# One kernel of four residual blocks on eight cores: the order of weight splits, a value fold, a unit of scores and a modulation

## The chip, the cores and the metric

The kernel runs on the 8 NeuronCores of one Trainium2 chip. Each core takes 4 of the 32 sequences (256 tokens, two tiles of 128) and runs the same program on them, with no exchange between cores. The time is that of the slowest core, in microseconds on the device. The engines of a core are TensorE (PE in the profile), VectorE (DVE), ScalarE (ACT), GpSimd (POOL), and SyncE (SP), whose queue here only issues transfers.

## The reference, cut to what matters

```python
x = x + xattn0(layernorm(x), ctx)      # 16 heads, 4 key heads of 128, rms norm, rope, causal, keys of ctx ahead of those of x
x = x + ffn0(layernorm(x))             # sum over 8 factors of x @ factor, / sqrt(8), + bias
x = x + xattn1(layernorm(x), ctx, tok) # compressed queries and keys, 16 heads, rope part, a window of 9 keys by token number
x = x + ffn1(layernorm(x))

def ffn1(x):                           # the part that most of the change is about
    attn = attention(rmsnorm(x, ln1), Wq, Wk, Wv, Wo)      # 16 heads of 16, causal
    mod = 0.1 * tanh(attn @ A)                             # A: 256 x 16, the adapter
    h = rmsnorm(x, ln2)
    gate = silu(h @ W_in.T + mod * (h @ A) @ B)            # B: 16 x 1024
    return x + (gate * (h @ W_up.T)) @ W_down.T
```

The input x is 32 sequences of 64 tokens of 256 columns, in float32, as are all weights.

## The kernel before

Each engine has its own instruction list, written out by hand as a list of calls; inside a call the waits on semaphores stand ahead of the instructions. An engine works strictly along its list, so the order of the calls is the schedule. TensorE's list makes products and transposes into eight banks of PSUM, ACT copies most of them out and makes exponents, DVE makes maxima, sums, reciprocals, layer norms and ropes, POOL makes powers, the normalising of probabilities and rope sums.

The attention of the three kinds is cut into 16 units: 0 to 7 for the first block, 8 to 11 for the third, 12 to 15 for the fourth, where tile 0 has units 12 and 13 and tile 1 has 14 and 15. A unit v passes these calls: scores (`scores2` or `scores3`, TensorE), `max1(v)` (DVE: maximum L985, subtraction L988), `exp1(v)` (ACT), `invert1(v)` (DVE: sum L994, reciprocal L996), `normalize(v)` (POOL, L373), `transpose_probs(v)` (TensorE, L1349), `probs_out(v)` (ACT, L611), `attend2` or `attend3` (TensorE). Scores need the one bank `s_ps` to be free, that is the subtraction of the unit before.

Large products are made as three products of parts: a weight or activation is split into a high part (a rounded copy, made by ACT) and a low part (the difference, made by POOL or DVE), and `matmul3` adds high by low, low by high, high by high (L113 to L115). So each weight of the last block passes a copy on ACT and a subtraction on POOL: `gate_weights(0..3)` on ACT and `gate_weights(0..7)` on POOL for W_up and W_in, `down_high` and `down_low` for W_down, `wb_high` (ACT) and `wb_low` (DVE) for the adapter's rows B. These calls are dealt out by hand among the others. `norm_weights(c)` (POOL) scales the query and key weights of the last block by its first norm.

The value weights are folded ahead of the last block: `fold_g` multiplies Wo by A, `spread_g` (DVE) lays the result out by heads, `fold_u` (TensorE, eight products) multiplies Wv by that into `n_ps`, and `fold_u_out` (ACT, two copies) writes `wu`, of which `values3` makes the values. `n_ps` is also the bank of the transposed tiles (`transpose_x`), `qT_ps` that of the transposed queries of the third block (`transpose_q2(0..7)`, copied out by `queries2T` on ACT). The queries of that block come from `queries2(i)`; `nope(i)` (ACT) copies one part out, `rope2(i)` (DVE) and `rope_add2(i)` (POOL) rotate the other; `scores2(w)` needs the copies of two `queries2T`.

In the last block `up(m)` and `gate(m)` are products for tile m // 2 and half m % 2 of the 1024 columns. `modulate(m)` adds the adapter's term to the gate's bank and needs `modulation(t)` of its tile (DVE, four operations L1080 to L1085 with waits between them, since each reads what one before wrote). `gate_tanh`, `gated`, `act_high`, `act_low`, `transpose_act` and `down` end the block.

Of the kernel before, what the change touches and what calls it, by code (L numbers as in the profile page):

```python
# [21 lines left out]
P = 128  # L22
D = 256
CK = D // P
# [93 lines left out]
def program(nc, dram):  # L118
    with ExitStack() as ctx:
# [208 lines left out]
        def _(pool):  # L328
# [12 lines left out]
            def rstd_of(layer, t):  # L341
                if layer == 0:
                    pool.wait_ge(s["halves_done"], 1)
                pool.wait_ge(of("var_done", t), layer + 1)
                pool.tensor_tensor(rstd[:, t:t + 1], var[:, t:t + 1], minus_half[:, 0:1], ALU.pow).then_inc(of("rstd_done", t), 1)
# [24 lines left out]
            def normalize(v, blocks):  # L370
                pool.wait_ge(s["inv_done"], v + 1)
                p = prob[:, v % 2].rearrange("p (b k) -> p b k", b=blocks)
                pool.tensor_tensor(p, p, along(s_inv[:, v % 2, 0:blocks], 2, 512 // blocks), ALU.mult).then_inc(s["pn_done"], 1)  # L373
# [8 lines left out]
            def add_bias(t):  # L382

                pool.wait_ge(of("xn_done", t), 2)
                pool.wait_ge(s["seg_in"], 32)
                pool.tensor_tensor(xres[:, t], xres[:, t], bias[:], ALU.add).then_inc(of("bias_done", t), 1)
# [5 lines left out]
            def rope_add2(i):  # L392
                heads = slice(4 * (i % 2), 4 * (i % 2) + 4)
                pool.wait_ge(s["rope2_done"], i + 1)
                if i >= 2:
                    pool.wait_ge(s["tr2_ready"], i - 1)
                pool.tensor_tensor(qf[:, heads, KC:], q2c[:, heads], q2s[:, heads], ALU.add).then_inc(s["add2_done"], 1)  # L397

            def clear_b():

                pool.wait_ge(s["mod_in"], 16)
                pool.memset(wb[:], 0.0).then_inc(s["wmul_done"], 1)

            def norm_weights(c):

                pool.wait_ge(s["mod_in"], 16)
                pool.wait_ge(s["late_in"], 3 * 16)
                pool.tensor_tensor(wa_s[:, c], wa[:, c], along(ln12[:, 1, c], 1, RA), ALU.mult)
                pool.tensor_tensor(wqk_s[:, :, c], wqk[:, :, c], along(along(ln12[:, 0, c], 1, 2), 2, D), ALU.mult
                                   ).then_inc(s["wmul_done"], 1)  # L410

            def gate_weights(k):

                row, cols = (k // 2 + CK) % (2 * CK), slice(k % 2 * FH, (k % 2 + 1) * FH)
                pool.wait_ge(s["wghi_done"], k // 2 + 1)
                pool.tensor_tensor(wg_lo[:, row, cols], wg_raw[:, row, cols], wg_hi[:, row, cols].bitcast(F32), ALU.subtract  # L416
                                   ).then_inc(s["wglo_done"], 1)
# [5 lines left out]
            def add_y(t):  # L423
                pool.wait_ge(of("xn_done", t), 4)
                pool.tensor_tensor(xres[:, t], xres[:, t], xn[:, t], ALU.add).then_inc(of("y_added", t), 1)
# [43 lines left out]
            normalize(7, 4)  # L469
            rstd_of(2, 0)  # L470
            clear_b()
            rope_add2(0)
            rope_add2(1)
            norm_weights(0)
            gate_weights(0)
            rope_add2(2)
            gate_weights(1)
            norm_weights(1)
            rstd_of(1, 1)
            rope_add2(3)  # L480
            gate_weights(2)
            add_bias(1)
            gate_weights(3)
            normalize(8, 8)
            rstd_of(2, 1)
            gate_weights(4)
            normalize(9, 8)
            gate_weights(5)
            rope_add2(4)
            rope_add2(5)  # L490
            rope_add2(6)
            gate_weights(6)
            rstd_of(3, 0)
            rrms_of(0)
            rope_add2(7)
            add_y(0)
            gate_weights(7)
            normalize(10, 8)
            normalize(11, 8)
            down_low(0)  # L500
            normalize(12, 8)
# [11 lines left out]
        def _(act):  # L513
# [154 lines left out]
            def nope(i):  # L668

                b = i % 2  # L670
                act.wait_ge(s["q2_ready"], i + 1)
                if i >= 2:
                    act.wait_ge(s["tr2_ready"], i - 1)
                act.activation(qf[:, 4 * b:4 * b + 4, 0:KC], q_ps[b].rearrange("p (h n) -> p h n", n=P)[:, :, 0:KC], ACT.Copy
                               ).then_inc(s["nope_done"], 1)

            def queries2T(i):
                w, b = i // 2, i % 2
                act.wait_ge(s["tr2_ready"], i + 1)

                act.wait_ge(s["s_ready"], U1 + max(w - 1, 0))
                act.activation(q2T[:, w % 2, 4 * b:4 * b + 4].rearrange("p h t -> p (h t)"), qT_ps[:], ACT.Copy).then_inc(s["q2t_done"], 1)
# [3 lines left out]
                act.activation(g_sb[:], n_ps[:, 0:CK * RA].rearrange("p (c r) -> p c r", c=CK), ACT.Copy).then_inc(s["gfold_done"], 1)  # L686

            def fold_u_out():
                act.wait_ge(s["job_ready"], 11)
                act.wait_ge(s["late_in"], 3 * 16)  # L690
                for c in range(CK):
                    last = act.activation(wu[:, c], n_ps[:, c * D:(c + 1) * D], ACT.Copy, scale=ln12[:, 0, c:c + 1])
                last.then_inc(s["wu_done"], 1)

            def queries3(t):
# [27 lines left out]
            def gate_weights(k):  # L723
                row = (k + CK) % (2 * CK)
                act.wait_ge(s["wg_in"], 32)
                act.activation(wg_hi[:, row], wg_raw[:, row], ACT.Copy).then_inc(s["wghi_done"], 1)
# [97 lines left out]
            attention0_out(7)  # L824
            nope(2)
            queries2T(0)
            fold_u_out()
            queries2T(1)
            gate_weights(1)
            nope(3)  # L830
            queries2T(2)
            gate_weights(2)
            x_high(1, 1)
            exp1(8)
            queries2T(3)
            gate_weights(3)
            probs_out(8)
            exp1(9)
            x_high(2, 1)
            attention_out(8)  # L840
            compressed_high(1)
            nope(4)
            probs_out(9)
            nope(5)
# [19 lines left out]
            down_high(1)  # L864
            probs_out(12)
            exp1(13)
            up_out(0)
            probs_out(13)
            down_high(2)
# [2 lines left out]
            down_high(3)  # L872
            queries3(1)
            ha_out(1)
            wb_high()
            u_out(1)
            tanh(0)
            exp1(14)
# [14 lines left out]
        def _(dve):  # L893
# [339 lines left out]
            mean_square(1)  # L1233
            norm_x(3, 1)
            rms_rows(1)
            x_low(3, 1)
            keys3(1)
            wb_low()
            modulation(0)
            max1(14)  # L1240
            invert1(14)
            max1(15)
            invert1(15)
            gated(0)
# [12 lines left out]
        def _(pe):  # L1257
# [53 lines left out]
            def transpose_x(layer, t):  # L1311

                if layer == 0:
                    pe.wait_ge(s["ident_in"], 16)
                if layer == 1:
                    pe.wait_ge(s["wn_done"] if t == 0 else s["wu_done"], 4 if t == 0 else 1)
                if layer == 3:
                    pe.wait_ge(of("qclo_done", 1) if t == 0 else of("ha_done", 0), 1)
                pe.wait_ge(of("xn_done", t) if layer < 3 else of("yh_done", t), layer + 1 if layer < 3 else 1)
                src = xn if layer < 3 else yh  # L1320
                for c in range(CK):
                    last = pe.transpose(x_bank(layer, t)[:, c * P:(c + 1) * P], src[:, t, c * P:(c + 1) * P], ident[:])
                last.then_inc(of("xT_ready", t), 1)
# [107 lines left out]
                        last = pe.matmul(n_ps[:, c * RA:(c + 1) * RA], wof[:, i, c * P:(c + 1) * P], wa[:, i], start=i == 0, stop=i == CK - 1)  # L1431
                last.then_inc(s["job_ready"], 1)

            def fold_u():
                pe.wait_ge(s["gx_done"], 1)

                for c in range(CK):
                    for i in range(CK):
                        last = pe.matmul(n_ps[:, c * D + i * P:c * D + (i + 1) * P], wv[:, i, c * P:(c + 1) * P],
                                         gx[:, i].rearrange("p h r -> p (h r)"), start=True, stop=True)  # L1440
                last.then_inc(s["job_ready"], 1)

            def ffn0(t):
# [27 lines left out]
            def transpose_q2(i):  # L1471
                pe.wait_ge(s["nope_done"], i + 1)
                pe.wait_ge(s["add2_done"], i + 1)
                if i:
                    pe.wait_ge(s["q2t_done"], i)
                else:
                    pe.wait_ge(s["qt_done"], NC)
                for h in range(4):
                    last = pe.transpose(qT_ps[:, h * P:(h + 1) * P], qf[:, 4 * (i % 2) + h], ident[:])
                last.then_inc(s["tr2_ready"], 1)  # L1480
# [248 lines left out]
            attend0(7)  # L1729
            queries2(2)  # L1730
            transpose_q2(0)
            fold_u()
            project_out0(7)
            transpose_q2(1)
            queries2(3)
# [3 lines left out]
            transpose_q2(3)  # L1739
            ffn0(1)  # L1740
            scores2(1)
            transpose_probs(8)
            attend2(0)
            transpose_x(2, 1)
            compress(1)
# [36 lines left out]
            attend3(1)  # L1782
            scores3(2)
            up(2)
            gate(1)
            scores3(3)
            transpose_probs(14)
            modulate(0)
            modulate(1)
# [98 lines left out]
```

## Time and profile before

| | |
|---|---|
| median of 3 runs | 176.54 us (176.07 to 176.76) |
| the profiled execution | 176.11 us |
| its span on the slowest core (7) | 174.1 us |
| spans of the 8 cores | 172.7 to 174.1 us |
| TensorE busy | 154.4 us (89%), 1072 products and transposes |
| VectorE, ScalarE, GpSimd busy | 98.9, 97.6, 88.4 us |
| transfers | 19.02 MB, nearly all before 92 us |

The span goes from the first to the last instruction of a core; the rest of the time lies around it. Times of rows are counted from the span's start. Products are pipelined, and their ends in the profile are modelled, so that the start of the next one tells more than the end of one.

### The profile page before, as it was taken

The numbers are of one execution on the slowest core, as the hardware profiler recorded it, in microseconds if no ns is written. First come the engines' busy times: TensorE is split into PE (matmuls) and PEld (weight loads), VectorE is DVE, ScalarE is ACT, GpSimd is POOL, SyncE is SP. The second block draws the span as 40 slices with busy tenths as digits, with TensorE's granted clock in tenths as the row PEclk, the third lists the DMA queues.
The fourth block names the chain that finished last, engine by engine and source line by source line (L and its number), as shares of the span: only waits on it lengthen the run. The fifth ranks groups of instructions, "written<-read, shape, count | busy, mean of one in ns | idle before, by whom it ended". The sixth has DMA issues, their size and how long they took to land. (4 is left out here: it accounts for less than half of the span.)

```text
span 174.1 us, 3220 instructions; the slowest of 8 cores (172.7 to 174.1 us)
## 1 busy us (share of the span) xinstructions
PE 154.4 (89%) x1072; PEld 114.4 (66%) x1072; DVE 98.9 (57%) x224; ACT 97.6 (56%) x309; POOL 88.4 (51%) x96
## 2 busy tenths in 40 slices
PE   0495999889998999999899977998999989979993
PEld 0232444566786778998688655777777776666893
DVE  1534268895799465233435676359545723777670
ACT  2323767898686775586336565355764368253320
POOL 1244273659689667966309997368252830060000
PEclk9999999999999999999999999999999999978999
DMA  7799998099814203399580000000000000000000
GB/s 159 233 304 325 304 351 195 16 362 324 282 45 126 60 2 108 101 258 297 168 252 9 4 2 0 0 6 0 4 0 0 4 0 0 4 0 0 0 32 32
DMA packets 5615, 19.02 MB, mean 109 GB/s; under 512 B 1040, under 2 KB 1744, under 8 KB 4832
## 3 DMA queue, kind: packets, MB, share of 16 engines
q1 hardware_dynamic: 5456, 18.76, 35.7%
q8 instruction: 9, 0.15, 0.3%
q10 hardware_dynamic: 144, 0.07, 0.1%
q14 instruction: 6, 0.05, 0.1%
HBM read 18.56 MB, written 0.26 MB: 108 GB/s over the span
## 5 line engine op out<-in xcount | busy, mean ns | idle before, releaser
L373 POOL TENSOR_TENSOR prob<-prob,s_inv 128x512 f32<-128x512 f32 x16 | 17.0, 1065 | 23.5 <-DVE s_inv L996 19.6
L352 POOL TENSOR_TENSOR rs<-ms,minus_half 128x4 f32<-128x4 f32 x12 | 13.4, 1117 | 11.9 <-DVE ms L939 11.7
L562 ACT ACTIVATE sq<-q_ps 128x128 f32<-128x128 f32 x48 | 12.6, 281 | 6.8 <-PE q_ps L1267 3.3
L611 ACT ACTIVATE probT<-t_ps 128x512 f32<-128x512 f32 x16 | 9.5, 596 | 12.2 <-PE t_ps L1349 12.1
L1375 PE MATMUL out_ps<-wo,att 128*128 128x256 f32 x64 | 15.2, 381 | 0.0
L360 POOL TENSOR_TENSOR qr<-qc,qs 128x512 f32<-128x512 f32 x10 | 12.7, 1266 | 4.8 <-DVE qs L963 4.8
L1375 PEld LDWEIGHTS out_ps<-wo,att 128*128 128x128 f32 x64 | 11.5, 190 | 1.6 <-issue 0.4
L598 ACT ACTIVATE prob<-s_ps,s_bias 128x128 f32<-128x128 f32 x32 | 11.3, 376 | 1.2 <-DVE s_bias L971 1.1
L397 POOL TENSOR_TENSOR qf<-qc,qs 128x256 f32<-128x256 f32 x8 | 6.0, 752 | 10.8 <-DVE qs L1054 10.8
L952 DVE TENSOR_TENSOR qn<-q_ps,rs 128x512 f32<-128x512 f32 x12 | 8.2, 687 | 5.7 <-POOL rs L352 4.7
L1349 PE MATMUL t_ps<-ident,prob 128*128 128x128 f32 x64 | 9.9, 277 | 1.6 <-POOL prob L373 1.6
L562 ACT ACTIVATION_READ_ACCUMULATOR sq<-q_ps 128x1 f32 x48 | 10.2, 212 | 0.0
L416 POOL TENSOR_TENSOR wg_lo<-wg_raw,wg_hi 128x512 fp32r<-128x512 f32 x8 | 10.2, 1269 | 0.0
L961 DVE TENSOR_TENSOR qc<-qn,cos_w 128x512 f32<-128x512 f32 x10 | 9.3, 934 | 1.2 <-POOL qr L360 0.9
L1277 PE MATMUL q_ps<-wq,xT_f 128*128 128x512 f32 x20 | 9.5, 598 | 0.2 <-DVE qn L952 0.2
L1349 PEld LDWEIGHTS t_ps<-ident,prob 128*128 128x128 f32 x64 | 7.4, 140 | 3.3 <-POOL prob L373 1.9
L380 POOL TENSOR_TENSOR fsum<-fsum,fac 128x512 f32<-128x512 f32 x7 | 9.1, 1295 | 0.0
L605 ACT ACTIVATE prob<-sq 128x512 f32<-128x512 f32 x8 | 5.0, 631 | 7.0 <-DVE sq L988 6.9
L1336 PEld LDWEIGHTS s_ps<-keysT,qT 128*128 128x128 f32 x64 | 8.1, 191 | 0.7 <-issue 0.5
L1336 PE MATMUL s_ps<-keysT,qT 128*128 128x128 f32 x64 | 8.5, 276 | 0.0
L1361 PE MATMUL o_ps<-probT,vals 128*128 128x256 f32 x32 | 8.4, 385 | 0.0
L994 DVE TENSOR_REDUCE s_sum<-prob 128x8 f32<-128x512 f32 x8 | 5.5, 685 | 5.0 <-ACT prob L605 5.0
(230 smaller groups left out, 411.1 us busy)
## 6 DMA issues: line engine op xcount, KB each, us to landing
mla_v<-in_mla_v SPq DMA_DIRECT2D x1, 2560.0 KB, 14.0
wq<-in_wq SPq DMA_DIRECT2D x4, 512.0 KB, 13.4
wo<-in_wo SPq DMA_DIRECT2D x4, 512.0 KB, 17.0
fac<-in_factors SPq DMA_DIRECT2D x7, 256.0 KB, 2.6
mla_q<-in_mla_q SPq DMA_DIRECT2D x1, 1280.0 KB, 5.4
mod_w<-in_mod_w SPq DMA_DIRECT2D x1, 1024.0 KB, 8.5
wg_raw<-in_w_upT SPq DMA_DIRECT2D x1, 1024.0 KB, 10.8
wg_raw<-in_w_inT SPq DMA_DIRECT2D x1, 1024.0 KB, 13.0
```

The source lines that it names most:

```text
L352: pool.tensor_tensor(rs[:, j % 2], ms[:, j % 2], minus_half[:, 0:G], ALU.pow).then_inc(s["rs_done"], 1)
L360: pool.tensor_tensor(qr[:, n % 2], qc[:], qs[:], ALU.add).then_inc(s["radd_done"], 1)
L373: pool.tensor_tensor(p, p, along(s_inv[:, v % 2, 0:blocks], 2, 512 // blocks), ALU.mult).then_inc(s["pn_done"], 1)
L416: pool.tensor_tensor(wg_lo[:, row, cols], wg_raw[:, row, cols], wg_hi[:, row, cols].bitcast(F32), ALU.subtract).then_inc(s["wglo_done"], 1)
L562: last = act.activation(sq[:, g], q_ps[j % 2][:, g * HD:(g + 1) * HD], ACT.Square, accum_out=ss[:, j % 2, g:g + 1])
L598: last = act.activation(prob[:, b, k * P:(k + 1) * P], s_ps[:, k * P:(k + 1) * P], ACT.Exp, bias=s_bias[:, b, k:k + 1], accum_out=s_sum[:, ...
L611: act.activation(probT[:, v % 2], t_ps[:], ACT.Copy).then_inc(s["pt_done"], 1)
L961: dve.tensor_tensor(qc[:], qn[:, j % 2], along(cos_w[:, k], 1, G), ALU.mult)
L1277: last = pe.matmul(q_ps[j % 2], xT_f[:, c, t], wks[:, c] if kind == "s" else wq[:, g, c], start=c == 0, stop=c == CK - 1)
L1336: pe.matmul(s_ps[:, k * P:(k + 1) * P], qT[:, b, q, 2 * h:2 * h + 2].rearrange("p h t -> p (h t)"), keysT[:, SPT * t + q, g], start=k == 0 ...
L1349: last = pe.transpose(t_ps[:, k * P:(k + 1) * P], prob[:, v % 2, k * P:(k + 1) * P], ident[:])
L1375: last = pe.matmul(out_ps[:, t * D:(t + 1) * D], att0[:, u % 2, h], wo[:, g * HPG + h], start=g == 0 and h == 0, stop=g == G - 1 and h == ...
```

## The change

The operations and their operands stay as they are, but for the bank of the value fold. What changes is the place of calls in the lists, and the waits that go with it.

- TensorE: `fold_u` is cut in two, `fold_u(0)` and `fold_u(1)`, writes `qT_ps` instead of `n_ps`, waits for the fourth `queries2T`, and stands around unit 8's transposes. `transpose_x(1, 1)` waits for `fold_g`'s copy in place of `wu`, and `transpose_q2(4)` waits for `wu`. `scores3(3)` (unit 15) goes ahead of `gate(1)`.
- ACT: `fold_u_out` and the weight copies `gate_weights(1..3)` go to later places; `wb_high` goes ahead of `up_out(0)`.
- POOL: both `norm_weights` go ahead of the first rope sums; parts of `gate_weights`, `add_bias(1)` and `normalize` change places.
- DVE: `wb_low` goes ahead of `x_low(3, 1)`; `modulation(0)` goes from ahead of unit 14's maximum to behind unit 14's reciprocal.

```diff
@@ POOL @@
             clear_b()
+            norm_weights(0)
+            norm_weights(1)
             rope_add2(0)
             rope_add2(1)
-            norm_weights(0)
             gate_weights(0)
+            gate_weights(1)
             rope_add2(2)
-            gate_weights(1)
-            norm_weights(1)
             rstd_of(1, 1)
             rope_add2(3)
+            add_bias(1)
             gate_weights(2)
-            add_bias(1)
-            gate_weights(3)
             normalize(8, 8)
             rstd_of(2, 1)
+            gate_weights(3)
+            normalize(9, 8)
             gate_weights(4)
-            normalize(9, 8)
             gate_weights(5)
             rope_add2(4)
             rope_add2(5)
             rope_add2(6)
-            gate_weights(6)
             rstd_of(3, 0)
             rrms_of(0)
             rope_add2(7)
             add_y(0)
+            gate_weights(6)
+            normalize(10, 8)
             gate_weights(7)
-            normalize(10, 8)
             normalize(11, 8)
@@ ACT @@
             def fold_u_out():
-                act.wait_ge(s["job_ready"], 11)
+                act.wait_ge(s["job_ready"], 12)
                 act.wait_ge(s["late_in"], 3 * 16)
                 for c in range(CK):
-                    last = act.activation(wu[:, c], n_ps[:, c * D:(c + 1) * D], ACT.Copy, scale=ln12[:, 0, c:c + 1])
+                    last = act.activation(wu[:, c], qT_ps[:, c * D:(c + 1) * D], ACT.Copy, scale=ln12[:, 0, c:c + 1])
...
             queries2T(0)
-            fold_u_out()
             queries2T(1)
+            nope(3)
             gate_weights(1)
-            nope(3)
             queries2T(2)
-            gate_weights(2)
             x_high(1, 1)
             exp1(8)
             queries2T(3)
-            gate_weights(3)
+            gate_weights(2)
             probs_out(8)
             exp1(9)
             x_high(2, 1)
             attention_out(8)
             compressed_high(1)
+            fold_u_out()
+            gate_weights(3)
             nope(4)
...
             exp1(13)
+            wb_high()
             up_out(0)
...
             ha_out(1)
-            wb_high()
             u_out(1)
@@ DVE @@
             rms_rows(1)
+            wb_low()
             x_low(3, 1)
             keys3(1)
-            wb_low()
-            modulation(0)
             max1(14)
             invert1(14)
+            modulation(0)
             max1(15)
@@ TensorE @@
                 if layer == 1:
-                    pe.wait_ge(s["wn_done"] if t == 0 else s["wu_done"], 4 if t == 0 else 1)
+                    pe.wait_ge(s["wn_done"] if t == 0 else s["gfold_done"], 4 if t == 0 else 1)
...
-            def fold_u():
+            def fold_u(c):
                 pe.wait_ge(s["gx_done"], 1)
-
-                for c in range(CK):
-                    for i in range(CK):
-                        last = pe.matmul(n_ps[:, c * D + i * P:c * D + (i + 1) * P], wv[:, i, c * P:(c + 1) * P],
-                                         gx[:, i].rearrange("p h r -> p (h r)"), start=True, stop=True)
+                pe.wait_ge(s["q2t_done"], 4)
+                for i in range(CK):
+                    last = pe.matmul(qT_ps[:, c * D + i * P:c * D + (i + 1) * P], wv[:, i, c * P:(c + 1) * P],
+                                     gx[:, i].rearrange("p h r -> p (h r)"), start=True, stop=True)
...
             def transpose_q2(i):
                 pe.wait_ge(s["nope_done"], i + 1)
                 pe.wait_ge(s["add2_done"], i + 1)
+                if i == 4:
+                    pe.wait_ge(s["wu_done"], 1)
...
             transpose_q2(0)
-            fold_u()
             project_out0(7)
...
             scores2(1)
+            fold_u(0)
             transpose_probs(8)
+            fold_u(1)
             attend2(0)
...
             up(2)
+            scores3(3)
             gate(1)
-            scores3(3)
             transpose_probs(14)
             modulate(0)
```

## Rows read from the trace of the kernel before

**Rows 1.** Spans and mean granted clock of two of the cores.
```profile
core 1: 173.2 us, clock 1.000
...
core 7: 174.1 us, clock 0.990
```

**Rows 2.** Windows by stage, core 7: length, engines' busy time, clock, DMA share, GB/s.
```profile
153.80:160.90 7.10, 6.84 (x57) 4.92 (x57) 4.95 (x9) 3.72 (x8) 2.23 (x2) 0.76 0.00 0
```

**Rows 3.** Chain of waits: start, length, instruction; up(3), then gate(2).
```profile
155.24 0.43 PE n_ps L113
...
161.60 0.23 PE q_ps L115
```

**Rows 4.** Timeline of PE, core 7, the end: start, length, instruction, idle before.
```profile
146.77 1.43 PE L1570 MATMUL s_ps<-kd,qm 64*64 64x64 f32 x32
...
153.81 0.65 PE L1349 MATMUL t_ps<-ident,prob 128*128 128x128 f32 x4 [0.91 <-POOL prob L373]
...
160.88 0.50 PE L113 MATMUL q_ps<-wg_hi,xT_lo 128*128 128x512 f32 x1
```

**Rows 5.** Timeline of PE, core 1, the end.
```profile
154.06 0.66 PE L1349 MATMUL t_ps<-ident,prob 128*128 128x128 f32 x4 [0.91 <-POOL prob L373]
...
160.04 0.51 PE L113 MATMUL q_ps<-wg_hi,xT_lo 128*128 128x512 f32 x1
```

**Rows 6.** Timeline of PE, core 7, the middle.
```profile
93.30 1.06 PE L1439 MATMUL n_ps<-gx,mod_w 128*128 128x128 f32 x8
94.19 1.89 PE L1375 MATMUL out_ps<-wo,att 128*128 128x256 f32 x8
...
104.34 0.66 PE L1349 MATMUL t_ps<-ident,prob 128*128 128x128 f32 x4 [0.69 <-POOL prob L373]
105.69 1.13 PE L1509 MATMUL o_ps<-probT,vdiag 128*128 128x256 f32 x4 [0.69 <-ACT probT L611]
```

**Rows 7.** Timeline of ACT, core 7, the middle.
```profile
94.39 0.84 ACT L692 ACTIVATE wu<-n_ps,late 128x256 f32<-128x256 f32 x2
...
97.05 1.05 ACT L726 ACTIVATE wg_hi<-wg_raw 128x1024 fp32r<-128x1024 f32 x1
98.00 0.38 ACT L674 ACTIVATE qf<-q_ps 128x256 f32<-128x256 f32 x1
...
110.72 0.38 ACT L674 ACTIVATE qf<-q_ps 128x256 f32<-128x256 f32 x1 [2.22 <-PE q_ps L115]
```

**Rows 8.** Timeline of DVE, core 7, the middle.
```profile
99.14 0.40 DVE L916 TENSOR_SCALAR xn<-xres,mv,rstd 128x256 f32<-128x256 f32 x1
...
102.39 0.20 DVE L996 RECIPROCAL s_inv<-s_sum 128x8 f32<-128x8 f32 x1
...
105.03 1.15 DVE L916 TENSOR_SCALAR xn<-xres,mv,rstd 128x256 f32<-128x256 f32 x1
```

**Rows 9.** Timeline of POOL, core 7, the middle.
```profile
102.01 1.27 POOL L416 TENSOR_TENSOR wg_lo<-wg_raw,wg_hi 128x512 fp32r<-128x512 f32 x1
103.25 1.03 POOL L373 TENSOR_TENSOR prob<-prob,s_inv 128x512 f32<-128x512 f32 x1
...
104.78 1.26 POOL L416 TENSOR_TENSOR wg_lo<-wg_raw,wg_hi 128x512 fp32r<-128x512 f32 x1
```

**Rows 10.** Timeline of DVE, core 7, the end.
```profile
148.48 0.28 DVE L1080 TENSOR_TENSOR mod<-th,ha 16x128 f32<-16x128 f32 x1 [0.26 <-ACT th L720]
...
149.59 0.69 DVE L985 TENSOR_REDUCE s_max<-s_ps 128x8 f32<-128x512 f32 x1
...
152.43 0.20 DVE L996 RECIPROCAL s_inv<-s_sum 128x8 f32<-128x8 f32 x1
152.94 0.69 DVE L985 TENSOR_REDUCE s_max<-s_ps 128x8 f32<-128x512 f32 x1 [0.31 <-PE s_ps L1570]
```

**Rows 11.** Timeline of POOL, core 7, the end.
```profile
152.71 1.04 POOL L373 TENSOR_TENSOR prob<-prob,s_inv 128x512 f32<-128x512 f32 x1 [10.06 <-DVE s_inv L996]
153.71 1.28 POOL L364 TENSOR_TENSOR wd_lo<-wd_raw,wd_hi 128x512 fp32r<-128x512 f32 x1
```

## The prediction

> **What bounds the kernel now.** I read the cores first: core 7 is the slowest, 174.1 us at a mean granted clock of 0.990, while core 1 takes 173.2 us at 1.000 [rows 1]. So about a microsecond of the profiled time is a fall of TensorE's clock on some cores. The windows by stage place it: from 153.8 to 160.9 core 7 is granted 0.76 [rows 2], and in the chain of waits one matmul of up(3) takes 0.43 us there against 0.23 us in gate(2) [rows 3], the 1.2 and the 2.4 GHz level. Core 1 starts the transposes of unit 14 at 154.06 and gate(2) at 160.04, core 7 at 153.81 and 160.88 [rows 4, 5]: 5.98 against 7.07 us, so the fall costs 1.09 us.
>
> Then I read the timelines of the four engines in the two places that the diff touches. TensorE is the engine that ends last; it loses time where another engine's queue holds back what it needs. In the middle (93 to 111 us) these are first the weight parts that lie on ACT and POOL ahead of work that TensorE waits for: TensorE stands idle 0.69 us before unit 8's transposes, for POOL, and 0.69 us before attend2(0), for ACT [rows 6]. Near the end it waits 0.91 us for unit 14's normalize [rows 4], and behind that the two units' softmax on DVE sets the pace.
>
> **The middle, step by step.** All times are on the clock of the kernel before.
> - fold_u goes from between transpose_q2(0) and project_out0(7). Its products started at 93.30, project_out0(7) at 94.19 [rows 6]: 0.89 us. Query transposes, queries2(3), scores2(0) come 0.89 earlier.
> - nope(3) goes ahead of gate_weights(1) on ACT. That copy started at 97.05, right behind queries2T(1), and nope(3) at 98.00 after it [rows 7]. Now queries2T(1) is 0.89 earlier and nope(3) follows it once queries2(3) is out, which I put at 96.4. That is 1.6 us earlier; rope2(3) and, behind it, the normalising of tile 1 (xn at 99.14, [rows 8]) follow by 1.6. Its power on POOL no longer stands behind norm_weights(1), which is done long before, so it is not late.
> - x_high(1,1) and exp1(8) no longer stand behind gate_weights(2) on ACT, so unit 8's reciprocal is 1.6 earlier: out at 102.39 + 0.20 = 102.59 before [rows 8], at 101.0 after.
> - normalize(8) stood behind gate_weights(3) on POOL, which ended at 102.01 + 1.27 = 103.28; it started at 103.25 [rows 9], 0.66 after its reciprocal. Now it is ahead of that part and starts with a lag of 0.08 (that of unit 14, [rows 10, 11]): 101.1, 2.2 earlier.
> - Unit 8's transposes, at 104.34 [rows 6], could come 2.2 earlier; but fold_u(0), half of 0.89, now lies behind scores2(1), so I take 2.0. fold_u(1) runs while ACT copies the transposed probabilities, in the 0.69 us gap before attend2(0) [rows 6]. Without these gaps the fold would cost its 0.89 again.
> - norm_x(2,1) took 1.15 us at 105.03, since it met gate_weights(4) on POOL, 104.78 to 106.04; the same operation took 0.40 at 99.14 [rows 8, 9]. It will meet gate_weights(3) instead, about 2 us earlier, and end before attend2(0) is through.
> - fold_u_out and gate_weights(3) now lie ahead of nope(4) on ACT: 0.84 + 1.05 = 1.89 us into an idle time of 2.22 [rows 7]. It fits with 0.3 to spare; uncovered it would cost up to 1.89. transpose_q2(4), which newly waits for wu, and the products queued behind it come some 3 us after the copy.
>
> From nope(4) on, everything comes 2.0 us earlier. The bounds: 0.9 if only fold_u's place is gained, 2.2 if nothing new is late. Four moves I cost at nothing: norm_weights goes into POOL's wait for the first rope2; wb_high (no more than the 1.05 of a copy as wide, [rows 7]) into ACT's wait for up(0); wb_low into DVE's wait for x_high(3,1); gate_weights(6) leaves the power of tile 0 alone, but norm_x(3,0) is queued behind rope2(7) on DVE anyway. No DMA is moved, and SP's wait for clear_b is met as before.
>
> **The end, step by step**, with the middle's shift left out.
> - Unit 14's scores end at 146.77 + 1.43 = 148.20 [rows 4], but DVE starts the maximum at 149.59, because modulation(0) runs from 148.48 to there, 1.11 us [rows 10]. After, the maximum starts at 148.25: 1.34 earlier, and the reciprocal moves from 152.43 to 151.09.
> - scores3(3) ahead of gate(1) waits for unit 14's subtraction, at 149.7 (two operations behind 148.25); TensorE, through up(2) with six products of 0.23 [rows 3], gets there at 149.6. gate(1) and the transposes queue behind this 0.1 us, where TensorE had 0.91 idle [rows 4]. Unit 15's scores are there at 151.4, no longer late.
> - Now modulation(0) is next on DVE behind unit 14's reciprocal, at about 151.2. With its 1.11 it would end at 152.3, so that unit 15's maximum starts 0.6 earlier than at 152.94 [rows 10].
> - But at 151.37 (reciprocal's end 151.29 plus 0.08) POOL starts normalize(14), 1.04 us, and right behind it down_low(3), 1.28 us [rows 11]; before, modulation(0) ran while POOL did nothing. The row of norm_x(2,1) shows what such an operation of DVE does: it lasted to 106.18, 0.14 after POOL's [rows 8, 9]. modulation(0) is four operations with waits between them. The first is through before POOL has begun. The second, at 151.5, waits for normalise's end at 152.5. POOL then has down_low(3) queued, and a gap in DVE's row lets it in: 152.5 + 1.28 = 153.8. What is left of modulation (about 0.4 of its 1.11, an estimate) ends at 154.2. So unit 15's maximum starts at 154.2, 1.26 later than before.
> - The rest hangs on DVE: exponent, sum, gated(0), gated(1), act_low(0), gate(2). On core 1, whose clock did not fall, gate(2) starts (160.04 − 0.25) − 152.94 = 6.85 us behind unit 15's maximum on core 7's clock [rows 4, 5, 10]. I keep that distance, so gate(2) and all behind it come 1.26 later. The bounds are −0.62 (no meeting with POOL) and +1.6 (DVE let in only behind both, with all four operations still to run).
>
> The Trainium skill ("SBUF — State Buffer", section "Who interferes with whom") states such a lock: a DVE operation that uses two ports, and GpSimd, block each other for a whole instruction, and one with two SBUF inputs blocks against GpSimd's reads. The 1.15 us row agrees. By that rule modulation's first and last operations, with two SBUF inputs each, can be blocked too, which keeps the sum at +1.26; without the rule it is −0.62.
>
> **Sum.** Profiled execution 176.11 = span 174.1 + 2.01 around it; it is 0.43 under the median of 176.54, inside the runs' 176.07 to 176.76. Core 1 without a fall: 173.2 − 2.0 + 1.26 + 2.01 = 174.5. Core 7 with a fall that costs as much as now: 174.1 − 2.0 + 1.26 + 2.01 = 175.4. A fall in the same place would cost less, as TensorE then waits for DVE; a later one, over gate(2), costs all of it. I take the middle: 174.9.
>
> **Rivals.**
> - No meeting on DVE (chance 0.25): POOL is kept off until modulation is through, or its small operations pass. For it: the first operation starts ahead of normalise. Against: the waits between the four. The end gains 0.62: 172.6 without a fall, 173.5 with one; middle 173.0.
> - The middle does not gain (0.10): a queue that I think covered is not, say ACT before nope(4), or norm_weights gets in on POOL ahead of tile 0's normalising and delays it by an operation of 1.04 (that of normalise, as wide, [rows 11]). Of 2.0 some 0.7 is left: 176.2.
> - Slower (0.05): the clock. TensorE now waits for DVE three times between 153 and 160, and at the low level each microsecond of full-rate products takes 0.43/0.23, that is 0.87 more [rows 3]. From 174.5 it takes 2.9 us to pass 177.4, that is 3.4 us of products in gate(2), gate(3) and down(0) at the low level, a fall three times as dear as the 1.09 now: 177.5 and more. Against it: the idle 0.69 us twice over at 103 to 106 [rows 6] cost core 1 no clock, its mean is 1.000 [rows 1]. The Trainium skill ("TensorE: Matmul & The Clock Gate", section "What's actually happening") says that the default is throttled and activity releases it, which speaks for this rival; the fall on core 7 agrees with it.
>
> **Numbers.** Half a per cent (175.66 to 177.42 around the median) is about what a measurement of this kernel can tell from no change. The forecast's own case has 0.60: 174.4 to 175.5. Faster takes nine tenths of it and the first rival: 0.79. Same gets the second rival and the rest: 0.16; slower 0.05. The range: 172.8 leaves out a part of the first rival, 176.2 the last one and half of the second.
>
> **What would show it.** After: nope(3) ahead of gate_weights(1); normalize(8) right at its reciprocal; attend2(0) some 2 us earlier against transpose_q2(0); nope(4) not behind ACT's copies. At the end: unit 14's maximum 0.05 behind its scores; modulation's operations of 0.2 to 0.3 us lengthened to about 1 us beside POOL, and 3.1 us, not 1.2, between unit 14's reciprocal and unit 15's maximum. If those stay short, the first rival holds. The prediction is wrong if the middle's gain is given back before 148 us, or if the cores' clocks differ more than they do now.

## The result and the profile after

The changed kernel took 175.32 us, the median of 21 executions (174.17 to 176.96), against 176.51 us for 21 executions of the kernel before (175.55 to 178.68). The ratio is 0.994 with a 95% interval of 0.9915 to 0.9964: faster by 1.2 us, a little more than the half per cent that can be told from no change. The forecast was 174.9 us, so it missed by 0.4 us; the range of 172.8 to 176.2 holds the time.

The profiled execution took 174.17 us with a span of 172.1 us. No core stands out in it by a fallen clock, as cores 0 and 7 did before [rows 1]. The spans and mean granted clocks of its fastest and its slowest core:

```profile
core 4: 171.6 us, clock 0.999
...
core 6: 172.1 us, clock 1.000
```

In the experiments below part of the cores, of the kernel before too, ran at a mean clock of 0.84, and in the last set (g1 to g3) all were granted less than full clock somewhere between 16 and 60 us, so that the last set is read by its ratios to the kernel before.

The rows that follow are of core 6. The first fence is the timeline of TensorE in the middle (start, length, instruction, idle before), which answers to [rows 6]:

```profile
92.87 0.60 PE L1480 MATMUL qT_ps<-ident,qf 128*128 128x128 f32 x4
93.31 1.89 PE L1375 MATMUL out_ps<-wo,att 128*128 128x256 f32 x8
...
101.89 0.71 PE L1438 MATMUL qT_ps<-gx,mod_w 128*128 128x128 f32 x4
102.44 0.60 PE L1349 MATMUL t_ps<-ident,prob 128*128 128x128 f32 x4
...
103.72 1.13 PE L1510 MATMUL o_ps<-probT,vdiag 128*128 128x256 f32 x4 [0.24 <-ACT probT L611]
...
107.68 0.58 PE L113 MATMUL q_ps<-wqa_hi,qcT_lo 96*128 96x512 f32 x1
```

transpose_q2(0) starts at 92.87, as before (92.86 on core 7 of the kernel before). project_out0(7) follows directly; the fold lies at 101.89 and in the gap ahead of attend2(0), of which 0.24 us of idle time is left where 0.69 stood. Unit 8's transposes come 1.90 us earlier than in [rows 6], attend2(0) 1.97. The last line is queries2(4): 14.81 us behind transpose_q2(0), where the kernel before took 16.78 (core 7) and 16.80 us (core 2). So the middle gave 1.99 us.

ACT, DVE and POOL in the same stretch, for [rows 7], [rows 8] and [rows 9]:

```profile
96.39 0.38 ACT L674 ACTIVATE qf<-q_ps 128x256 f32<-128x256 f32 x1
96.67 1.05 ACT L726 ACTIVATE wg_hi<-wg_raw 128x1024 fp32r<-128x1024 f32 x1
...
106.43 0.82 ACT L692 ACTIVATE wu<-qT_ps,late 128x256 f32<-128x256 f32 x2
107.15 1.06 ACT L726 ACTIVATE wg_hi<-wg_raw 128x1024 fp32r<-128x1024 f32 x1
108.76 0.38 ACT L674 ACTIVATE qf<-q_ps 128x256 f32<-128x256 f32 x1 [0.55 <-PE q_ps L115]
```

```profile
97.54 0.40 DVE L916 TENSOR_SCALAR xn<-xres,mv,rstd 128x256 f32<-128x256 f32 x1
...
100.68 0.20 DVE L996 RECIPROCAL s_inv<-s_sum 128x8 f32<-128x8 f32 x1
...
103.34 0.74 DVE L916 TENSOR_SCALAR xn<-xres,mv,rstd 128x256 f32<-128x256 f32 x1
```

```profile
100.97 1.05 POOL L373 TENSOR_TENSOR prob<-prob,s_inv 128x512 f32<-128x512 f32 x1 [0.52 <-DVE s_inv L996]
...
102.66 1.27 POOL L416 TENSOR_TENSOR wg_lo<-wg_raw,wg_hi 128x512 fp32r<-128x512 f32 x1
```

nope(3) is at 96.39, ahead of the copy, 1.61 us earlier than before. Unit 8's reciprocal is 1.71 earlier, and normalize(8) starts 0.09 us behind its end, where it lagged 0.66. nope(4) still waits for TensorE, not for the copies: 0.55 us of idle time is left ahead of it.

The end, on DVE and POOL, for [rows 10] and [rows 11]:

```profile
146.30 0.69 DVE L985 TENSOR_REDUCE s_max<-s_ps 128x8 f32<-128x512 f32 x1 [1.89 <-PE s_ps L1571]
...
149.13 0.20 DVE L996 RECIPROCAL s_inv<-s_sum 128x8 f32<-128x8 f32 x1
149.25 0.24 DVE L1080 TENSOR_TENSOR mod<-th,ha 16x128 f32<-16x128 f32 x1
149.52 1.01 DVE L1083 TENSOR_SCALAR modT<-mod 16x128 fp32r<-16x128 f32 x1
150.54 1.23 DVE L1084 TENSOR_SCALAR modT<-mod 16x128 fp32r<-16x128 f32 x1
151.81 0.28 DVE L1085 TENSOR_TENSOR modT<-mod,modT 16x128 fp32r<-16x128 f32 x1
152.12 0.69 DVE L985 TENSOR_REDUCE s_max<-s_ps 128x8 f32<-128x512 f32 x1
```

```profile
149.41 1.04 POOL L373 TENSOR_TENSOR prob<-prob,s_inv 128x512 f32<-128x512 f32 x1 [8.71 <-DVE s_inv L996]
150.42 1.28 POOL L364 TENSOR_TENSOR wd_lo<-wd_raw,wd_hi 128x512 fp32r<-128x512 f32 x1
```

This is the meeting: the second operation of modulation(0) starts while normalize(14) runs and ends 0.08 us behind it (150.53 against 150.45), the third ends 0.07 behind down_low(3) (151.77 against 151.70). In the kernel before, with POOL idle, they took 0.21 and 0.22 us. Unit 15's maximum stands 2.99 us behind unit 14's reciprocal, in [rows 10] 0.51.

TensorE in the same place, for [rows 4] and [rows 5]:

```profile
152.24 0.71 PE L1627 MATMUL q_ps<-wb,modT 128*128 128x512 f32 x2 [0.61 <-DVE modT L1085]
...
154.88 0.63 PE L1585 MATMUL o_ps<-probT,u_pairs 128*16 128x64 f32 x16 [0.54 <-ACT probT L611]
...
156.34 0.66 PE L1349 MATMUL t_ps<-ident,prob 128*128 128x128 f32 x4 [0.83 <-POOL prob L373]
...
158.96 0.50 PE L113 MATMUL q_ps<-wg_hi,xT_lo 128*128 128x512 f32 x1
```

The last line is gate(2). From queries2(4) to it the changed kernel takes 158.96 − 107.68 = 51.28 us; the kernel before took 160.04 − 109.87 = 50.17 (core 1) and 159.59 − 109.44 = 50.15 (core 2), neither with a fall. So the end lost 1.1 us of the 1.99, and 0.9 is left.

### The profile page after: what moved, and what is told of

Its sections match the earlier page's. It is cut to its first block and busy times, and to the rows that moved or that the text cites. A ratio compares the mean times of both kernels' runs of the same rounds, so it can differ in the third digit from the quotient of the medians.

```text
span 172.1 us, 3223 instructions; the slowest of 8 cores (171.6 to 172.1 us)
## 1 busy us (share of the span) xinstructions
PE 153.6 (89%) x1072; PEld 113.8 (66%) x1072; DVE 99.3 (58%) x224; ACT 97.8 (57%) x309; POOL 88.5 (51%) x96
## 5 line engine op out<-in xcount | busy, mean ns | idle before, releaser
L985 DVE TENSOR_REDUCE s_max<-s_ps 128x8 f32<-128x512 f32 x8 | 5.5, 688 | 5.9 <-PE s_ps L1571 4.4
L345 POOL TENSOR_TENSOR rstd<-var,minus_half 128x1 f32<-128x1 f32 x8 | 4.6, 571 | 7.9 <-DVE var L912 7.7
```

## The experiments

All diffs are against the changed kernel, but for e2. Spans are medians over the cores at a mean clock of 0.997 and above. The kernel before has 173.2 us in the set of e1 to e4 and 172.7 in that of e4_again and f1 to f3; the changed kernel has 172.0 in its own 21 executions (156 records), so that spans are compared with it across sets.

Distances in a trace are taken from transpose_q2(0) to queries2(4) for the middle (16.80 before, 14.81 after) and from queries2(4) to gate(2) for the end (50.15 and 51.28). They are the surer measure: on all profiled cores at 0.974 and above they agree within 0.06 us for one kernel, but for the three cores whose clock fell near the end.

**e1: the middle alone.** The four moves of the end are undone.

```diff
-            wb_high()
             up_out(0)
...
+            wb_high()
             u_out(1)
...
-            wb_low()
             x_low(3, 1)
             keys3(1)
+            wb_low()
+            modulation(0)
             max1(14)
             invert1(14)
-            modulation(0)
...
-            scores3(3)
             gate(1)
+            scores3(3)
```

> The middle's edits alone: modulation(0), wb_low, wb_high and scores3(3) stand where they stood before. If the middle is worth 2.0 us and the end costs (the forecast), cores whose clock does not fall take about 171.0 us, 2.0 less than before and 0.8 less than after, and the time is 0.988 of before. If the whole gain came from the end, the time is that of before, 1.00.

Measured: the median span of 31 core records is 171.2 us, 2.0 under the kernel before in the same set and 0.8 under the changed kernel. On core 0 the middle takes 107.91 − 93.11 = 14.80 and the end 158.06 − 107.91 = 50.15 us. So the middle's gain is carried to gate(2) whole, and the edits at the end alone lose what the changed kernel loses.

**e2: the end alone.** The four moves of the end, put into the kernel before; the diff is against that one.

```diff
+            wb_high()
             up_out(0)
...
-            wb_high()
...
+            wb_low()
             x_low(3, 1)
             keys3(1)
-            wb_low()
-            modulation(0)
             max1(14)
             invert1(14)
+            modulation(0)
...
-            gate(1)
             scores3(3)
+            gate(1)
```

> The end's edits alone, on the kernel before. If modulation(0) meets POOL and costs 1.1 to 1.3 us more than the 1.34 it frees, cores without a fall of the clock take about 174.0 us (173.0 before), unit 15's maximum starts about 1.2 us later than before, and the time is 1.003 to 1.008 of before. If the meeting does not set gate(2), unit 15 comes 0.6 us earlier and the time is 0.996.

Measured: a median span of 174.45 us (30 records), 1.25 over the kernel before in the same set. On core 0 the end takes 160.57 − 109.30 = 51.27 us, as in the changed kernel. DVE there, the second and third operation of modulation(0):

```profile
151.14 1.01 DVE L1083 TENSOR_SCALAR modT<-mod 16x128 fp32r<-16x128 f32 x1
152.17 1.22 DVE L1084 TENSOR_SCALAR modT<-mod 16x128 fp32r<-16x128 f32 x1
```

The same two stretched operations: the end loses its 1.1 us whatever the middle does. With e1, the two halves of the change add up: −1.99 and +1.1.

**e3: down_low(3) out of the meeting.** POOL's last weight part goes behind unit 15's normalize.

```diff
             normalize(14, 8)
-            down_low(3)
             normalize(15, 8)
+            down_low(3)
```

> The changed kernel with down_low(3) behind normalize(15) on POOL, so that only normalize(14) can meet modulation(0). If POOL's lock holds up modulation once for each POOL operation, the second tensor_scalar falls from 1.23 to about 0.22 us, unit 15's maximum starts 1.0 us earlier than in the changed kernel, and cores without a fall take about 170.9 us; the time is 0.988 of before. If the operations of modulation are long for another reason (16 partitions of a weight part, their waits), they stay at 1.0 and 1.2 us and the time stays 0.994. If down(0) then waits for the late weight part, about 0 is gained in spite of the short operation.

Measured: a median span of 171.4 us (30 records); the end takes 157.75 − 107.26 = 50.49 us on core 2, 0.79 less than in the changed kernel. Its DVE and then its POOL:

```profile
149.12 1.01 DVE L1083 TENSOR_SCALAR modT<-mod 16x128 fp32r<-16x128 f32 x1
150.15 0.22 DVE L1084 TENSOR_SCALAR modT<-mod 16x128 fp32r<-16x128 f32 x1
...
150.71 0.69 DVE L985 TENSOR_REDUCE s_max<-s_ps 128x8 f32<-128x512 f32 x1
...
154.66 0.76 DVE L1103 SCALAR_TENSOR_TENSOR act_f<-silu,up_sb 128x512 f32<-128x512 f32 x1
...
156.06 1.04 DVE L1103 SCALAR_TENSOR_TENSOR act_f<-silu,up_sb 128x512 f32<-128x512 f32 x1
```

```profile
154.83 1.72 POOL L364 TENSOR_TENSOR wd_lo<-wd_raw,wd_hi 128x512 fp32r<-128x512 f32 x1
```

With nothing queued behind normalize(14) the third operation takes 0.22 us, not 1.23, and the maximum follows 1.0 us sooner behind the reciprocal. So the 1.23 us in the changed kernel was down_low(3). Not all of the 1.0 us arrives. down_low(3) now starts while gated(0)'s product runs (154.66 to 155.42) and takes 1.72 us instead of 1.28; gated(1)'s product then starts while down_low(3) runs, takes 1.04 instead of 0.69 us, and TensorE waits for it.

**e4 and e4_again: modulation(0) where DVE waits for ACT.** It goes between unit 14's subtraction and sum, into the time in which ACT makes the exponent (0.70 us idle on DVE). e4_again is the same kernel once more.

```diff
             max1(14)
-            invert1(14)
             modulation(0)
+            invert1(14)
             max1(15)
```

> The changed kernel with modulation(0) between unit 14's subtraction and its sum on DVE, where DVE waits 0.70 us for the exponent and POOL does nothing. By the forecast's mechanism all four operations are short (0.2 to 0.3 us), unit 14's sum starts 0.45 us later, unit 15's maximum 2.3 us earlier than in the changed kernel, gate(2) 2.0 to 2.5 us earlier, and cores without a fall take 169.5 us: 0.980 of before. If unit 14's late normalize holds up TensorE instead, less than 0.5 us is gained over the changed kernel.

> The changed kernel with modulation(0) in unit 14's exponent gap once more, for its time. By the rows of its first run gate(2) starts 2.4 us earlier than in the changed kernel at the same start of queries2(4), so cores without a fall take 169.5 us and the time is 0.980 of before; if a fall of the clock on one core decides in most executions, 0.985.

Measured: median spans of 169.85 (44 records) and 169.5 us (33), 3.35 and 3.2 under the kernel before in their sets and 2.15 and 2.5 under the changed kernel. DVE and TensorE of core 2:

```profile
147.31 0.27 DVE L1080 TENSOR_TENSOR mod<-th,ha 16x128 f32<-16x128 f32 x1
147.62 0.21 DVE L1083 TENSOR_SCALAR modT<-mod 16x128 fp32r<-16x128 f32 x1
...
148.41 0.69 DVE L994 TENSOR_REDUCE s_sum<-prob 128x8 f32<-128x512 f32 x1
149.13 0.20 DVE L996 RECIPROCAL s_inv<-s_sum 128x8 f32<-128x8 f32 x1
149.33 0.69 DVE L985 TENSOR_REDUCE s_max<-s_ps 128x8 f32<-128x512 f32 x1
```

```profile
107.40 0.58 PE L113 MATMUL q_ps<-wqa_hi,qcT_lo 96*128 96x512 f32 x1
...
156.24 0.50 PE L113 MATMUL q_ps<-wg_hi,xT_lo 128*128 128x512 f32 x1
```

All of modulation is short, the sum stands 2.43 us behind unit 14's maximum in place of 2.11, and unit 15's maximum 0.20 behind the reciprocal in place of 2.99. The end takes 48.84 us, 2.4 less than in the changed kernel and 1.3 less than in the kernel before. The 1.3 us have two parts that no run separates: unit 14's maximum no longer stands behind modulation(0), 1.34 us for the 0.32 by which the sum is later, and unit 15's maximum finds its scores ready, 0.20 us behind the reciprocal where [rows 10] have 0.51. By an estimate the early scores are needed for this: behind gate(1), six products of 0.23 us [rows 3], they would end about 1.4 us later and hold up that maximum.

**f1 to f3: one step of the middle undone each.** In f1 TensorE makes the old fold in its old place once more, as work that nobody reads; in f2 nope(3) stands behind gate_weights(1) on ACT again; in f3 gate_weights(3) stands ahead of normalize(8) on POOL again.

```diff
@@ f1, TensorE @@
             transpose_q2(0)
+            fold_old()
             project_out0(7)
@@ f2, ACT @@
-            nope(3)
             gate_weights(1)
+            nope(3)
@@ f3, POOL @@
             gate_weights(2)
+            gate_weights(3)
             normalize(8, 8)
             rstd_of(2, 1)
-            gate_weights(3)
```

> The changed kernel with the old fold added: eight products into the old bank, read by nobody, back between transpose_q2(0) and project_out0(7). From transpose_q2(0) to queries2(4) it took 16.78 us before and 14.81 in the changed kernel. If the fold's old place was on the path, all of its 0.89 comes back: 15.7. If the path ran through the weight parts on ACT and POOL alone, it stays 14.8.

> The changed kernel with gate_weights(1) ahead of nope(3) on ACT again. If nope(3) sets rope2(3) and the normalising of tile 1 behind it, it starts about 0.85 us later and transpose_q2(0) to queries2(4) takes 15.6 us. If the copy was covered there, 14.8.

> The changed kernel with gate_weights(3) ahead of normalize(8) on POOL again. normalize(8) would start at 101.65 in place of 100.97, and unit 8's transposes, which fold_u(0) holds to 102.44 now, at 102.75: 0.3 us of the 0.7 shows, and transpose_q2(0) to queries2(4) takes 15.1 us. If normalize alone set the transposes, 15.5; if it was covered, 14.8.

Measured, each in one profiled execution. f1, TensorE of core 0, transpose_q2(0) and queries2(4):

```profile
92.14 0.60 PE L1487 MATMUL qT_ps<-ident,qf 128*128 128x128 f32 x4
...
107.84 0.58 PE L113 MATMUL q_ps<-wqa_hi,qcT_lo 96*128 96x512 f32 x1
```

15.70 us, 0.89 more than the changed kernel: the fold's old place costs just its length. f2, ACT of core 2:

```profile
95.56 1.05 ACT L726 ACTIVATE wg_hi<-wg_raw 128x1024 fp32r<-128x1024 f32 x1
96.50 0.38 ACT L674 ACTIVATE qf<-q_ps 128x256 f32<-128x256 f32 x1
```

nope(3) stands 4.24 us behind transpose_q2(0) (92.26) where it stood 3.52, and the middle takes 107.78 − 92.26 = 15.52 us, 0.71 more. f3, POOL of core 2:

```profile
98.96 2.52 POOL L416 TENSOR_TENSOR wg_lo<-wg_raw,wg_hi 128x512 fp32r<-128x512 f32 x2
101.43 1.05 POOL L373 TENSOR_TENSOR prob<-prob,s_inv 128x512 f32<-128x512 f32 x1
```

normalize(8) is back to a lag of 0.73 us behind its reciprocal, and the middle takes 107.84 − 92.68 = 15.16 us, 0.35 more. 0.89 + 0.71 + 0.35 = 1.95 of the 1.99 us: undone one at a time, the three steps account for the middle's gain.

**g1, g2, g3: timed against the kernel before on one chip.** g1 puts scores3(3) behind gate(1) again, g2 is e4's kernel, g3 the changed kernel.

```diff
@@ g1, TensorE @@
             up(2)
-            scores3(3)
             gate(1)
+            scores3(3)
```

> The changed kernel with scores3(3) behind gate(1) again, modulation(0) left where the change puts it. Unit 15's scores are then there at about 150.6, still ahead of its maximum at 152.1, so cores without a fall of the clock take 171.9 us as in the changed kernel. If the order of scores and gate decides how often a core's clock falls, a core falls in 0.2 to 0.4 of its executions as in the kernel before; if the idle time behind modulation decides, in about 0.07 as in the changed kernel.

> modulation(0) in unit 14's exponent gap, a third time, for an interval: cores without a fall 169.6 us, the time 0.978 to 0.985 of before.

> The changed kernel itself beside the others on one chip: cores without a fall 171.9 us; the time 0.994 of before.

| | median us | ratio to the kernel before | 95% |
|---|---|---|---|
| kernel before | 177.24 | | |
| g1, scores behind gate products | 176.46 | 0.9952 | 0.9927 to 0.9978 |
| g2, modulation in the exponent's wait | 173.82 | 0.9799 | 0.9759 to 0.9838 |
| g3, changed kernel | 176.21 | 0.9933 | 0.9901 to 0.9965 |

g3 repeats the result. g1 agrees with it within the intervals, and its end takes 51.23 to 51.28 us on its eight cores, as that of the changed kernel: with modulation(0) where the change has it, the place of unit 15's scores is worth nothing, as DVE comes to them too late either way. g2 is faster than both kernels, by 2% (1.6 to 2.4) than the one before.

**The clock.** The fall that the prediction counted stands late in the span. Here are the windows of two cores at a mean clock of 0.990: core 4 of e1, which has the old end, and core 0 of e4_again (length, busy time of PE, PEld, DVE, ACT and POOL, granted clock, DMA share, GB/s):

```profile
152.00:156.00 4.00, 4.00 (x23) 2.88 (x23) 3.05 (x6) 2.20 (x4) 1.92 (x2) 0.57 0.00 0
```

```profile
16.00:20.00 4.00, 4.00 (x7) 1.55 (x6) 2.06 (x4) 1.19 (x2) 1.80 (x2) 0.57 0.99 328
```

They are two different falls with one mean. The late one is that of [rows 2]; the early one lies in the first products, which the diff does not touch. In the 86 profiled records at a mean clock of 0.974 and above, the late fall is in 3 of 14 with modulation(0) ahead of unit 14's maximum (the kernel before and e1), and in none of 72 with it behind (the changed kernel, e2, e3, e4, f1 to f3, g1 to g3).

The early fall makes core 0 of e4_again 171.4 us long against 169.3 of core 2, 2.1 us more; core 4 of e3 and core 3 of e1 show it too, with the same 0.57 from 16 to 20 us. Not all of this is the clock. Here are the row of products behind the wait for the value weights (wvc) and the row that starts eight products later, on core 0 and then on core 2 of e4_again:

```profile
15.62 2.82 PE L1287 MATMUL s_ps<-wvc,cT 128*128 128x512 f32 x4 [3.30 <-DMA wvc<-in_wv_ctx]
...
20.82 1.88 PE L1277 MATMUL q_ps<-wq,xT_f 128*128 128x512 f32 x4
```

```profile
15.14 1.96 PE L1287 MATMUL s_ps<-wvc,cT 128*128 128x512 f32 x4 [0.81 <-DMA wvc<-in_wv_ctx]
...
18.65 1.88 PE L1277 MATMUL q_ps<-wq,xT_f 128*128 128x512 f32 x4
```

The eight products take 5.20 us against 3.51, so the clock costs 1.7; the other 0.5 is that the weights land later. On cores 4 of e3, 3 of e1, 1 of g1, 3 and 7 of g2 and 7 of g3, which is the changed kernel itself, the eight products take 5.20 or 5.21 us as well. On all seven TensorE had waited 1.9 to 3.3 us for wvc just before; core 1 of the kernel before waited 2.64 and kept its clock. Late transfers alone can cost as much: core 2 of e1, at full clock, waits 3.04 us for an earlier weight (wkc) and starts transpose_q2(0) at 94.86, the three others of its run at full clock at 92.93 to 93.23.

In the 21 executions of the changed kernel 12 of 168 core records show a mean clock of 0.99, with a median span of 174.1 us against 172.0 for the rest, 2.1 more as well; for the kernel before, in the first two sets of experiments, 36 of 96 are at 0.981 to 0.990, with 174.5 against 173.0. An execution takes the time of its slowest core: the 10 executions of the changed kernel with no such core lie between 174.17 and 175.32 us, the 11 with at least one between 175.27 and 176.96. The median of all, 175.32, is the edge between two groups. The rows account for 0.9 of the 1.2 us that the change gained; rarer falls may give the rest, which no run separates.

What starts the late fall, and what makes it go away, isn't settled. In all three records it comes right behind the 0.91 us that TensorE waits for unit 14's normalize [rows 4]: on core 4 of e1 the wait ends at 151.70, and the clock from 152 to 154 is 0.52; on core 7 of the kernel before it ends at 153.81, and the clock from 154 to 156 is 0.61. With modulation(0) behind the maximum this wait is gone. But cores 1 and 2 of the kernel before wait 0.91 us too and keep full clock. The eight records of g1 have no late fall either, which speaks against the order of scores3(3) and gate(1). It is not that TensorE waits less on the whole: in the windows from 144 to 160 us it is busy 14.51 us on core 1 of the kernel before and 13.66 on core 6 of the changed one:

```profile
144.00:160.00 16.00, 13.66 (x155) 9.72 (x152) 12.04 (x23) 6.51 (x17) 3.33 (x3) 1.00 0.00 1
```

The 14 and the 72 records come from two and eleven executions only. All executions of these kernels in the result and the first two sets, most of them without a profile and so without a place for the fall, point the same way: falls of either kind are in 43 of 134 core records with modulation(0) ahead (the kernel before and e1) and in 21 of 340 with it behind (the changed kernel, e2 to e4, f1 to f3). This is an observation and no proof.

## Why the forecast came out as it did

- **The middle, −2.0: right, −1.99, and by its own terms.** fold_u's place 0.89 (f1: 0.89); nope(3) 1.6 earlier (1.61), so 0.71 beyond the fold (f2: 0.71); normalize(8) 2.2 earlier (2.28), of which fold_u(0) lets 2.0 through (unit 8's transposes 1.90, attend2(0) 1.97; f3: 0.35 for that step). norm_x(2,1) met gate_weights(3) as said, with 0.74 us instead of 1.15 and at no cost. Ahead of nope(4) 0.55 us of idle time stayed, where 0.3 was forecast.
- **The moves at no cost: right as far as the trace shows it.** transpose_q2(0) starts at 92.87 as before, so norm_weights and clear_b's wait cost nothing up to there. Between queries2(4) and unit 14's maximum nothing was given back: 149.59 − 2.0 − 1.34 makes 146.25, and the maximum starts at 146.30.
- **The end, +1.26: right in its mechanism but for one reason, +1.1.** The first operation of modulation(0) is nearly through when POOL starts (149.49 against 149.41), the second waits for normalize(14), down_low(3) then runs ahead of the third, and 0.42 us after its end (151.70) the maximum starts (forecast 0.4). What let down_low(3) in was not "a gap in DVE's row": the kernel waits behind the first and the third operation only, since the second and the third both read the result of the first. Nothing stands between these two; the second was there ahead of down_low(3) (149.52 against 150.42), the third came behind it (150.54). The difference lies in the times of POOL: I wrote 152.5 for the end of normalize(14), where 151.37 + 1.04 is 152.41, and the two operations start only 1.01 us apart. From unit 15's maximum to gate(2) it took 6.84 us (forecast 6.85).
- **The sum without a fall, 174.5: right.** The middle of the 10 executions with no core at 0.99 is 174.7 us, the profiled one 174.17.
- **The fall of the clock: wrong.** The step that failed is "A fall in the same place would cost less, as TensorE then waits for DVE; a later one, over gate(2), costs all of it. I take the middle: 174.9." Both cases took the late fall of [rows 2] as the one that comes back, at 1.09 us at most, giving 175.4. In its place the late fall was not seen again, and what about half of the executions do show makes a core 2.1 us longer; the records that show a fall of this size in its place (core 0 of e4_again, core 4 of e3, and core 7 of g3, the changed kernel) put it at 16 to 20 us, in a stretch of which the prediction says nothing, 1.7 us of it the clock and the rest a late transfer. With it the sum is 174.5 + 2.1 = 176.6, somewhat over the middle of those 11 executions, 176.1. That 174.9 came within 0.4 us of the median is in part luck: it lies in the group without a fall, and the median is the slowest execution of that group; one more with a fall in place of one without would have made it 175.81. That all 12 fallen core records of the changed kernel's 21 executions are early falls is argued from their price; the one profiled execution among them has none.
- **The rivals.** "No meeting on DVE" fell with the rows of 1.01 and 1.23 us, in the changed kernel and in e2. "The middle does not gain" fell with e1. "Slower by the clock" expected a dearer fall near 153 to 160 us; TensorE does wait longer there, and no fall came. The fall on core 7 does not show that idle time brings the lower clock, as the prediction reads it: core 1 waited the same 0.91 us and kept full clock, and the kernel whose TensorE is less busy near the end had no late fall.

What the place of modulation(0) is worth is shown twice: without the meeting's second half, down_low(3), 0.79 us come back (e3), and with modulation(0) in the exponent's wait 2.4 us (e4).

## What to carry to other kernels

A short operation that is put behind the one that releases another engine starts beside that engine: look at what it will meet there, and at what is queued behind on the other side; a gap in which its own engine waits for a third one (here DVE for ACT's exponent) is the better place. Work moved off a path is worth just what the path then finds free: unit 15's scores came earlier and bought nothing while DVE came to them late (g1). Where 1 us decides, count falls of the clock core by core and by place before a term for them goes into a sum: the same mean of 0.990 stood for 1.1 us in one place and for 1.7 in another, where a late transfer came on top.

## What the runs showed of the hardware

- Operations of DVE and POOL that met went through in the order in which they came. L1083 was there from 149.52, ahead of down_low(3) (150.42), and ended 0.08 us behind normalize(14); L1084 came behind down_low(3) (150.54) and waited for that to end. So two operations of 0.21 and 0.22 us took 1.01 and 1.23, 1.8 us more, beside two that POOL had queued back to back. The Trainium skill ("SBUF — State Buffer", section "Who interferes with whom") describes the pair of ports as locked for a whole instruction, first come first served; the rows agree, those of e3 below as well.
- What such a meeting costs: the one that came second took its own time and the overlap, less 0.13 to 0.15 us. This holds for L1083 and L1084, and for three meetings of e3 in which the DVE operation has two inputs in SBUF: gated(0)'s product behind normalize(15) (ended 154.87; 0.76 instead of 0.69 us), down_low(3) behind gated(0)'s product (1.72 instead of 1.28), gated(1)'s product behind down_low(3) (ended 156.55; 1.04 instead of 0.69). The first operation of modulation(0), also with two inputs, was still running for 0.08 us when normalize(14) started, and delayed nothing that can be seen (normalize(14) took 1.04 us, as without it).
- The mean granted clock of a core doesn't tell the price of a fall: 0.990 is what both the late fall and the early one leave, at 1.1 and 1.7 us. In the early one eight products stand in a row; in the late one TensorE would have waited in part anyway, 0.28 us for unit 15's normalize on core 2 of the kernel before and not at all on core 0, whose clock fell.
